# Decoder layer: where the expert weights are loaded and turned

### What does this kernel compute?

```python
x = layernorm(x + self_attention(x))          # 16 heads, a 3-tap convolution over heads, softmax
x = layernorm(x + cross_attention(x, ctx))    # one head
scores = x @ gate_w.T
mult1, mult2, idx = sparse_mixer_top2(scores)
for e in range(8):
    w_tok = mult1 * (idx[:, 0] == e) + mult2 * (idx[:, 1] == e)
    h = silu(x @ w1[e].T) * (x @ w3[e].T)
    out = out + w_tok[:, None] * (h @ w2[e].T)
x = layernorm(x + out)
```

### What does the change do?

Self-attention no longer loads, turns or copies expert weights, and two waits of TensorE on those copies go with them. In cross-attention the sync engine loads all 24 matrices untouched into three SBUF tensors, three matrices after every two context loads. After TensorE's last product of that stage it turns them into seven PSUM banks in rotation, and ScalarE copies each to `w_all`. One table tensor (`based`) shares its memory with `past`.

```diff
@@ self_attention, SyncE
-            def load_weights(e):
-                for m in range(3):
-                    need(sp, w_turned[m], 2 * e)
-                    sp.dma_start(staged[m][:], w_tiles[m][:, bass.ds(e, 1), :, :].rearrange("p a c h -> p (a c) h")
-                                 ).then_inc(landed[m], 16)
@@ self_attention, TensorE
-            def turn_weights(u, p, h, m):
-                pe.wait_ge(landed[m], 8 * (u - p) + 16)
-                if h == 0:
-                    need(pe, q_sb, u)
-                need(pe, res_done, u - 3 + h)
-                if h == 1 and p == 0:
-                    need(pe, w_copied[0], u - p + 2)
-                for c in range(4):
-                    last = nc.tensor.transpose(ps_x[:, c * P:(c + 1) * P], staged[m][:, c, :], ident[:])
-                last.then_inc(w_turned[m], 2)
...
             def x_transposes(u, p):
                 pe.wait_ge(x_landed[p], 8 * (u - p) + 16)
                 need(pe, q_sb, u)
                 need(pe, res_done, u - 2)
-                pe.wait_ge(w_copied[1 if p == 0 else 2], u - p + 2)
...
-            def heads_transposes(y, u, p):
+            def heads_transposes(y):
                 pe.wait_ge(heads_done, 2 * y + 2)
                 pe.wait_ge(q_sb, upto(y + 3, UNITS))
-                if u is not None:
-                    pe.wait_ge(w_copied[0 if p == 0 else 2], u - p + 2)
...
                 score(0)
-                if u is not None and (m := matrix(p, h)) is not None:
-                    turn_weights(u, p, h, m)
@@ self_attention, ScalarE
-            def copy_weights(u, p, m):
-                act.wait_ge(w_turned[m], u - p + 2)
-                nc.scalar.copy(w_all[:, bass.ds((u - p) * (3 * F // 2) + m * F, F)], ps_x).then_inc(w_copied[m], 2)
@@ cross_attention, tiles
+        natural = [tile(f"w_natural{m}", [P, E, 4, P]) for m in range(3)]
+        w_banks = (0, 1, 3, 4, 5, 6, 7)
...
-        based = tile("t_based", [P, NT, E])
+        based = past
@@ cross_attention, SyncE
-            for u in range(4):
-                load(u, u % 2)
+            def load_weights(e):
+                for m in range(3):
+                    sp.dma_start(natural[m][:, bass.ds(e, 1), :, :], w_tiles[m][:, bass.ds(e, 1), :, :]
+                                 ).then_inc(w_landed, 16)
+
+            for e in range(2):
+                for p in range(2):
+                    load(2 * e + p, p)
+                load_weights(e)
             with sp.Fori(2, UNITS // 2) as two:
                 for p in range(2):
                     load(2 * two + p, p)
+                load_weights(two)
@@ cross_attention, TensorE, after its last product
+            pe.wait_ge(w_landed, 16 * 3 * E)
+            for read in (x1T_sb, rank_read, cT_sb, x2T_sb, k_sb, v_sb, sub_done, gate_sb, res_done, pt_sb):
+                pe.wait_ge(read, UNITS)
+            for n in range(3 * E):
+                need(pe, w_copied, n - len(w_banks) + 1)
+                for c in range(4):
+                    last = nc.tensor.transpose(ps[:, w_banks[n % len(w_banks)], c * P:(c + 1) * P],
+                                               natural[n % 3][:, n // 3, c, :], ident[:])
+                last.then_inc(w_turned, 1)
@@ cross_attention, ScalarE, after its last unit
+            for n in range(3 * E):
+                act.wait_ge(w_turned, n + 1)
+                nc.scalar.copy(w_all[:, n * F:(n + 1) * F], ps[:, w_banks[n % len(w_banks)], :]).then_inc(w_copied, 1)
```

More of the change, by code:

```diff
@@ L63, in stage, with self_attention @@
     return u
-def self_attention(nc, ps, consts, dram, x_all, w_all):
+def self_attention(nc, ps, consts, dram, x_all):
     TG = 4
@@ L110, in self_attention @@
         nought = tile("nought", [P, TG])
-        staged = [tile(f"staged{m}", [P, 4, P]) for m in range(3)]
         ps_s = [ps[:, s, :] for s in range(TG)]
@@ L138, in self_attention @@
         root_done, bias_done, x1_done = sem("root_done"), sem("bias_done"), sem("x1_done")
-        landed = [sem(f"w_landed{m}") for m in range(3)]
-        w_turned = [sem(f"w_turned{m}") for m in range(3)]
-        w_copied = [sem(f"w_copied{m}") for m in range(3)]
         x_tiles = dram["x"].rearrange("(t b) s e -> (b s) t e", b=BT)
-        w_tiles = [dram["L0_ffn_w1"].rearrange("e (c f) h -> f e c h", c=4),
-                   dram["L0_ffn_w3"].rearrange("e (c f) h -> f e c h", c=4),
-                   dram["L0_ffn_w2"].rearrange("e h (c f) -> h e c f", c=4)]
         block = ctx.enter_context(nc.Block())
-        def matrix(p, h):
-            m = 2 * p + h
-            return m if m < 3 else None
         def item(i, h, lag):
@@ L178, in _ @@
                     load(2 * e + p, p)
-                load_weights(e)
             with sp.Fori(2, UNITS // 2) as two:
@@ L182, in _ @@
                     load(2 * two + p, p)
-                load_weights(two)
         @block.gpsimd
@@ L376, in step @@
                 if h == 0 and y is not None:
-                    heads_transposes(y, u, p)
+                    heads_transposes(y)
                 if h == 1 and u is not None:
@@ L488, in step @@
                     exponent(z[2], 1)
-                if u is not None and (m := matrix(p, h)) is not None:
-                    copy_weights(u, p, m)
                 if z is not None:
@@ L743, in _, with cross_attention @@
             nc.tensor.matmul(ps[:, 4, 0:P], bv_wide[:], consts["woT"][:], start=True, stop=True).then_inc(bias_mm, 1)
-def cross_attention(nc, ps, consts, dram, x_all, rows, carried, tile_row, tile_weights):
+def cross_attention(nc, ps, consts, dram, x_all, rows, carried, tile_row, tile_weights, w_all):
     TG = 4
@@ L834, in cross_attention @@
         opened = sem("opened")
+        natural = [tile(f"w_natural{m}", [P, E, 4, P]) for m in range(3)]
+        w_landed, w_turned, w_copied = sem("w_landed"), sem("w_turned"), sem("w_copied")
+        w_tiles = [dram["L0_ffn_w1"].rearrange("e (c f) h -> f e c h", c=4),
+                   dram["L0_ffn_w3"].rearrange("e (c f) h -> f e c h", c=4),
+                   dram["L0_ffn_w2"].rearrange("e h (c f) -> h e c f", c=4)]
+        w_banks = (0, 1, 3, 4, 5, 6, 7)
         ctx_tiles = dram["ctx_1024"].rearrange("(t b) s e -> (b s) t e", b=BT)
@@ L1645, in decoder @@
         prepare(nc, ps, consts, dram)
-        self_attention(nc, ps, consts, dram, x_all, w_all)
+        self_attention(nc, ps, consts, dram, x_all)
         carried = tile("carried", [P, E])
@@ L1649, in decoder @@
         tile_weights = tile("tile_weights", [P, NT], I32)
-        cross_attention(nc, ps, consts, dram, x_all, rows, carried, tile_row, tile_weights)
+        cross_attention(nc, ps, consts, dram, x_all, rows, carried, tile_row, tile_weights, w_all)
         experts(nc, ps, consts, rows, results, w_all, tile_row, tile_weights)
```

### What did one profiled run look like?

How to read it: one execution, slowest core, us unless ns; L and a number is a source line. 1 busy time by engine, 2 the same in 40 slices (tenths; PEclk the granted TensorE clock), 3 DMA queues, 4 the chain that set the end, 5 groups by cost and what they waited for, 6 DMA issues and landing times. The chain is left out here.

```text
span 1193.0 us, 29540 instructions
## 1 busy us (share of the span) xinstructions
PE 1029.4 (86%) x9223; PEld 761.0 (64%) x9223; DVE 839.5 (70%) x2209; ACT 749.9 (63%) x1399; POOL 585.1 (49%) x801
## 2 busy tenths in 40 slices
PE   2699999999999999867777741699999999999965
PEld 1255555555555555544555530699999999999931
DVE  1789899999899999436677775366666666666647
ACT  1688888888888888446566631355555555555526
POOL 1555555555555555002777777244444444444434
PEclk9899999999999999878778765799999999999988
DMA  3101010101010100011112112111111111111157
GB/s 74 36 10 37 10 37 9 35 9 35 9 35 9 35 0 1 1 54 36 64 61 75 42 48 63 43 50 47 47 47 45 47 47 45 47 47 44 39 177 248
DMA packets 70808, 55.09 MB, mean 46 GB/s; under 512 B 11207, under 2 KB 63569, under 8 KB 70753
## 3 DMA queue, kind: packets, MB, share of 16 engines
q1 hardware_dynamic: 50560, 33.13, 9.8%
q0 software_dynamic: 8416, 16.93, 4.3%
q10 hardware_dynamic: 11776, 4.36, 1.3%
HBM read 32.68 MB, written 22.16 MB: 46 GB/s over the span
## 5 line engine op out<-in xcount | busy, mean ns | idle before, releaser
L539 DVE SCALAR_TENSOR_TENSOR near<-ps,c_cw,near 128x512 f32<-128x512 f32 x256 | 177.3, 743 | 29.0 <-ACT near L445 29.0
L1483 DVE TENSOR_TENSOR f_hidden<-ps,f_silu 128x512 f32<-128x512 f32 x135 | 93.4, 692 | 130.9 <-ACT f_silu L1458 113.4
L1390 POOL DMA_INDIRECT results<-f_y,f_place x135 | 134.8, 998 | 33.8 <-POOL f_gate L1388 20.0
L907 POOL DMA_INDIRECT rows<-row,to x128 | 125.4, 980 | 42.4 <-issue 42.4
L305 PE MATMUL ps<-near,qT 128*64 128x512 f32 x512 | 137.7, 616 | 9.6 <-DVE near L547 9.6
L1453 ACT COPY f_w<-w_all 128x512 f32 x135 | 83.6, 619 | 97.2 <-PE ps L1428 96.2
L1414 PE MATMUL ps<-f_xT,f_w 128*128 128x128 f32 x1080 | 144.2, 277 | 0.0
L1419 PE MATMUL ps<-f_xT,f_w 128*128 128x128 f32 x1080 | 143.5, 276 | 0.0
L1428 PE MATMUL ps<-f_w,f_hidden 128*128 128x128 f32 x1080 | 142.7, 275 | 0.0
L199 POOL TENSOR_TENSOR near<-kpad,c_cw 128x1024 f32<-128x1024 f32 x64 | 121.8, 1924 | 35.9 <-ACT kpad L426 35.9
L1414 PEld LDWEIGHTS ps<-f_xT,f_w 128*128 128x128 f32 x1080 | 133.0, 194 | 0.0
(11 more groups left out here) (206 smaller groups left out, 1949.3 us busy)
## 6 DMA issues: line engine op xcount, KB each, us to landing
f_row<-rows SPq DMA_DIRECT2D x135, 65.0 KB, 1.8
c_parts<-results SPq DMA_DIRECT2D x16, 512.0 KB, 5.3
staged<-in_L_ffn_w SPq DMA_DIRECT2D x24, 256.0 KB, 4.1
x_in<-in_x SPq DMA_DIRECT2D x16, 256.0 KB, 2.9
ctx_in<-in_ctx SPq DMA_DIRECT2D x16, 256.0 KB
out<-c_done ACTq DMA_DIRECT2D x16, 256.0 KB, 5.1
results<-f_y,f_place POOLq DMA_INDIRECT x135, 2.3
rows<-row,to POOLq DMA_INDIRECT x128
```

What stands on the lines that cost most here:

```text
L539: nc.vector.scalar_tensor_tensor(out=near[half][:, :, j, :], in0=ps_k, scalar=consts["cw"][:, o, 1:2], in1=near[half][:, :, j, :], op0=ALU ...
L907: pool.indirect_dma_start(rows, bass.IndirectOffsetOnAxis(to[p][:, t, n:n + 1], 0), row[p][:, t, n, :], None).then_inc(scattered[p], 16)
L1390: pool.indirect_dma_start(results, bass.IndirectOffsetOnAxis(place[s][:, 0:1], 0), y[s][:], None, bounds_check=last_place, oob_is_err=Fals ...
L1483: nc.vector.tensor_tensor(hidden[p][:], ps_3[p], silu[p][:], ALU.mult).then_inc(hidden_done, 1)
```

### How fast was the old version?

| | us |
|---|---|
| median of 3 runs | 1196.05 (1194.8 to 1196.31) |
| the profiled execution, its own time | 1194.72 |
| its span | 1193.0 |
| TensorE busy (PE) | 1029.4 (86%) |
| VectorE busy (DVE) | 839.5 (70%) |
| ScalarE busy (ACT) | 749.9 (63%) |
| GpSimd busy (POOL) | 585.1 (49%) |

### What was expected?

The prediction took TensorE to set self-attention's pace, with VectorE close behind, and the added turns to be hidden behind GpSimd's scatters. It summed 1196 - 11 - 4 - 1 = 1180 us and said 1181 us, range 1174 to 1189.

### Did it help?

The kernel now needs 1.0% less time.

The kernel after took 1184.41 us (median of 4 runs, 1182.28 to 1185.07), the kernel before beside it 1195.73 us: a ratio of 0.990 with a 95% interval of 0.9886 to 0.9913, so 11.3 us less.

What follows compares the result with a forecast made beforehand.

Steps and rivals of the forecast that it cites:

- TensorE sets the pace, VectorE at 91% is close behind, so 11 of 12.7 us come back: Self-attention's steps: removing 24 groups of four transposes, 0.53 us of TensorE each, was counted as 11 us of 12.7.
- VectorE, at 91%, is close behind: Self-attention: VectorE, busy 344.9 of 380 us against TensorE's 375.9, lets only 11 of 12.7 us count.
- 4 us at the start: Self-attention's start: the first x no longer stands behind two matrices and their copies in one PSUM bank; 4 us counted.
- 12.3 us of idle time until three matrices had landed: Self-attention's start: TensorE's idle time before three staged weights landed, most of it expected to remain for constants and first x.
- The 24 turns are hidden behind the scatters, ending near 746 us: Cross-attention's end: turns costing 13.5 to 26.9 us after 728.9 us end near 746, before GpSimd's scatters end at 749.6.
- 1 us at the experts' start: Start of the experts, after cross-attention: perhaps 1 us won because they start on a faster TensorE.

### Why the forecast lay in its range, and which of its steps missed

The forecast was 1181 us, from 11 us in self-attention's steps, 4 us at its start and 1 us where the experts begin. 1184.4 us was measured, 11.3 us less than the 1195.7 beside it and not 15. Of the profiled execution's 9.7 us the steps gave 3.9 instead of 11, the start 6.2 instead of 4, and the experts' start 0.4 instead of 1; 1.0 was lost in cross-attention, and 0.2 came at the end. The start's error made up for a part of the steps' error, and the width of the range took the rest. That the time lay in it is in part luck.

**Main cause of the 11.3 us.** The larger part is the start, and the rest is the steady steps. The first x was transposed 6.2 us earlier (at 18.69 us instead of 24.87), and VectorE's residual addition of the first unit came 6.2 us earlier too (88.31 instead of 94.48), so nothing of it was lost on the way. The steps added 3.0 us up to unit 12 and 3.9 up to the last unit: they were held by a loop of waits through VectorE, GpSimd and ScalarE that left only 0.51 us per two units to gain. With the first expert's three matrices alone moved, the kernel took 1189.1 us against 1196.4. With the other 21 turns moved and the first three left, it took 1191.3 us, 4.7 us less by the ratio. The intervals of these two gains overlap (4.8 to 8.7 and 3.0 to 6.3 us), so the order of the two rests on the traces.

**"TensorE sets the pace, VectorE at 91% is close behind, so 11 of 12.7 us come back": the term of 11 us failed.** It measured 3.0 us between the residuals of units 0 and 12 and 3.9 by the last unit. The first half of the sentence was mostly right: followed back from one residual addition to an earlier one, by what released each instruction, the kernel before lies on TensorE for 186.6 of 228.8 us (what released an instruction is inferred from the semaphores, and waits under 0.15 us aren't listed). What it had wrong is how far below lies the next limit. Two units took 57.19 us before and 56.68 after; the three turns in them had held TensorE for 1.76 us (0.59 each, not 0.53), and 0.51 came back. In the changed kernel the same chain doesn't touch TensorE at all; it goes round through VectorE, GpSimd and ScalarE. There TensorE waits for VectorE's normalised heads ahead of the products of v, 14.3 us in twelve units instead of 3.0. Four transposes put back at that place, in the second step of a unit, cost nothing per unit in the steady stretch (that kernel took 1186.0 us in all, 1.6 more than the changed kernel, with overlapping intervals); in the first step, where VectorE waits for the scores behind them, 0.17 us of 0.59. Of the turns' cost 0.17 us per two units (0.51 less twice 0.17) wasn't separated: ScalarE's copies and a first and a second turn in one unit remain as causes.

**Is VectorE the pace, then?** "VectorE, at 91%, is close behind" names it as the next limit, and VectorE's work alone isn't that either. With 3.2 to 3.5 us of its work per two units left out, the kernels before and after took 1183.8 and 1174.5 us, 9.3 apart, where a VectorE that alone had held back the full gain would have put them 18 to 19 apart; two units became 1.0 to 1.1 us shorter. In the changed kernel two units take 56.68 us, of which VectorE is busy for 52.0, TensorE for 54.3, ScalarE for 48.4 and GpSimd for 31.6: no engine is full, and the steps hang on waits between them. VectorE's shifted scores need GpSimd's `shift`, VectorE's taps need ScalarE's, and TensorE's v needs VectorE's `heads`; each wait is 0.4 to 1.2 us on average, once or twice per unit. That this loop is the limit is read from the traces. Which latency in it would give most wasn't measured.

**What the share of busy time meant.** Four transposes are listed as 0.60 us long and the next group starts after 0.53, so the listed time runs over. With a part of VectorE's taps left out of the kernel before, TensorE read busy for 380.0 of 380 us, its view of waits was empty, and two units took 56.11 us: that is TensorE's own need, and here it was the pace. Yet the three turns in them were worth only 0.41 us, as without them the next limit stood at 55.70. A share near 100% can tell which engine is the pace; it doesn't tell how much of its work comes back. The Trainium skill, in "Perfetto Trace Analysis", section "Identifying the Most-Contended Engine", says that matmul busy time is a poor measure of how close a kernel is to roofline, as matmuls are pipelined, and names the share of peak FLOPs and the weight loads' busy share instead. In this trace the weight loads' share was 215.8 of 380 us, 57%, in the kernel before, whose matmul share was 98.9% (375.9 of 380 us), and 58% (219.4 us) in the one where TensorE waited for nothing: it didn't show that TensorE was the pace there.

**"4 us at the start": right in mechanism, too small in size.** It measured 6.2 us: 2.3 us of waiting for a weight matrix that lands behind x, and 3.9 us of two turns and copies through one PSUM bank. The forecast didn't price them one by one. It started from 12.3 us of idle time until three matrices had landed; that figure adds the wait of TensorE's matmuls (5.4 us) and those of its weight loads (5.7 and 1.2 us) for the same matrices, and the stall was 5.4 us, of which 3.4 stay in the changed kernel as a wait for x. A turn with its copy took 1.9 us there, where a steady turn takes 0.59 us of TensorE, as four transposes lasted 1.1 us instead of 0.66 and nothing else filled the wait for the copy.

**"The 24 turns are hidden behind the scatters, ending near 746 us": held.** They began 0.3 us after TensorE's last product and took 12.6 us, and their copies ended 5.9 us ahead of the last scatter's issue. The forecast end, counted from 729 us, allows 17 us; it took 14.8 us, as the granted clock went from 0.50 to 0.99 after the first 3.8 us of the turns and ScalarE then copied a matrix every 0.50 us, not 0.56. The loads didn't slow the scatters by more than this varies: from the first scatter to the last the kernel before took 187.9 us, the changed kernel 188.8, and three further kernels with the same loads 187.9, 187.9 and 188.3.

**"1 us at the experts' start": less than half of it, and not quite for the reason given.** The lead grew from 9.04 us at the last scatter to 9.46 in the experts' steady stretch, but the first products of the experts ran at a granted clock of 0.50, as before: TensorE had been idle for 13.4 us between the turns and the experts (26.2 us in the kernel before). The gain lies in the third group of eight products, which took 1.25 us instead of 1.70: the clock rose earlier in them in the changed kernel.

### What carries over to other kernels?

Before work is moved off an engine that reads nearly 100% busy, find the next limit below it, a loop through several engines included: the gain ends there. Then find what waits right behind the work: its price is what the engine behind would start earlier, and a wait for another engine just after that place makes it free. In a software pipeline over four engines, expect part of a removed duration (under a third here), and look first at the pipeline's fill, where every wait counts in full: loading and turning what is needed only later, ahead of the first input, cost 6 us here. The idle tail of a stage that another engine ends is a good place for such work, if its length is compared with the work at both clocks.

### What did the runs show of the hardware?

TensorE's clock rose during nothing but fp32 transposes. The windows view of the kernel after, before the 24 turns, in their first 3.8 us, in the rest, in the idle stretch after them, and at the experts' first products (PEclk is the granted clock):

```profile
700.00:720.30 20.30, 5.69 (x31) 4.81 (x31) 10.78 (x82) 5.54 (x13) 14.30 (x18) 0.50 0.14 47
720.40:724.20 3.80, 3.80 (x18) 3.80 (x19) 3.43 (x9) 1.90 (x4) 3.19 (x3) 0.50 0.23 70
724.20:733.00 8.80, 8.79 (x80) 8.55 (x78) 7.54 (x12) 8.71 (x19) 7.05 (x8) 0.99 0.32 93
733.00:746.40 13.40, 0.00 (x0) 0.00 (x0) 1.39 (x2) 1.62 (x4) 5.86 (x7) 0.69 0.13 40
747.40:750.50 3.10, 3.10 (x15) 3.10 (x16) 0.00 (x0) 1.95 (x3) 0.00 (x0) 0.50 0.29 64
```

The granted clock was 0.50 (1.2 GHz) in the stretch before, in which TensorE was busy 28%, stayed there for the first 3.8 us of the turns, and was 0.99 (2.4 GHz) for the rest. One transpose started 0.213 us after the other at first and 0.109 us after it at the higher clock, 0.86 and 0.44 us for a matrix. ScalarE's first copies began 0.86 us apart, at the rate of the turns; the last 21 took 10.57 us together, 0.50 us each, a little slower than the turns. The Trainium skill, in "TensorE: Matmul & The Clock Gate", section "Part 4: PE-mode transpose", says that the full clock doesn't engage for transposes; for the 96 transposes here, which the profile lists as MATMUL and which the kernel makes with `nc.tensor.transpose`, it did, and the measurement decides. The section's duration of about 275 ns for one 128 x 128 transpose, given beside a bf16 measurement, is near the 273 ns (median) of the fp32 ones here.
